# A strip without building counts first, preparation moved to the second strip, one-hots made five steps ahead

## The diff under test

Strip 0 no longer carries the counts of strip 1. These are issued in one piece on TensorE and ScalarE at the last step of strip 0; VectorE's one-hots for them stand at step 0 of strip 0. The preparation that stood at steps of strip 0 (bounds, splitting of weights, degrees, totals) stands at steps of strip 1, and with it the comparison of keys, which stood in the norm of batch 6. The first two jobs move from slots 54 and 63 to slots 85 and 94, the first chunk of layer 0 from slot 60 to slot 92. One-hots stand five steps ahead of their counts, in a ring of 6 pairs instead of 4; the messages' ring has 16 places instead of 17. In the preparation ahead of strip 0 the magnitudes of the weights are taken in batch 5 instead of 3, in the second room of the count matrix, and their sums stand behind all of strip 0's counts on TensorE.

```diff
-HOTS = 4
+HOTS = 6
-RING = 17
+RING = 16
-CHUNKS_FROM, CHUNKS_TO = [60] + [36] * (LAYERS - 1), SLOTS - 22
+CHUNKS_FROM, CHUNKS_TO = [NT + 43] + [36] * (LAYERS - 1), SLOTS - 22
-LEAD, LEAD_AT = 6, 3
-WEIGHTS_AT, DEGREES_AT, TOTALS_AT = (14, 24), (22, 27), 40
+LEAD, LEAD_AT = 6, [CHUNKS_FROM[0] - 10] + [3] * (LAYERS - 1)
+HOT_LEAD = 5
+WEIGHTS_AT, DEGREES_AT, TOTALS_AT, FIRST_JOB_AT = (10, 14), (20, 24), 30, NT + 36
...
+    if layer == 0:
+        due[0:2] = [(FIRST_JOB_AT, 0), (FIRST_JOB_AT, 1)]
...
+def hots_at(slot):
+
+    first = NT if slot == NT else slot + HOT_LEAD
+    return [(ahead // NT + 1, g) for ahead in range(first, slot + HOT_LEAD + 1) for g in groups_at(ahead % NT)
+            if NT <= slot and ahead // NT + 1 < NS]
...
-                if strip.q == 0 and i == DEGREES_AT[0]:
+                if strip.q == 1 and i == DEGREES_AT[0]:
                     prep.count_from(pe)
...
-                if layer == 0 and strip.s < NS - 1:
+                if strip.q == 0 and i == NT - 1:
+                    for g in range(SG):
+                        self.count(pe, strip.next(), g)
+                elif layer == 0 and 0 < strip.s < NS - 1:
                     for g in groups_at(i):
                         self.count(pe, strip.next(), g)
...
-                if layer == 0 and strip.s < NS - 1:
+                if strip.q == 0 and i == NT - 1:
+                    for j in range(SG // 2):
+                        self.keep(act, strip.next(), j)
+                elif layer == 0 and 0 < strip.s < NS - 1:
                     for g in groups_at(i):
                         if g % 2:
                             self.keep(act, strip.next(), g // 2)
...
-                if layer == 0 and strip.s < NS - 1:
-                    for g in groups_at(i):
+                if strip.q == 0 and i == 0:
+                    for g in range(SG):
                         self.hot(dve, strip.next(), g)
+                if layer == 0:
+                    for s, g in hots_at(slot):
+                        self.hot(dve, Strip(0, s), g)
...
-                if strip.q == 0:
+                if strip.q == 1:
                     prep.late(dve, i)
...
-        self.w_abs = fast.hp[:, 0, NT - WL * LAYERS // D:].rearrange("p t c d -> p (t c d)").bitcast(F32)
+        self.w_abs = rooms[1][:, 0:2 * LAYERS * WL].bitcast(F32)
...
             if it == 3:
-                act.wait_ge(self.weights_in, 16)
-                nc.scalar.activation(self.w_abs, self.w_all, ACT.Abs).then_inc(self.abs_done, 1)
+                copy(2, sh.key_t, 8, 4)
+                copy(3, sh.key_t, 12, 1)
...
-            if it == 6:
-                copy(2, sh.key_t, 8, 4)
-                copy(3, sh.key_t, 12, 1)
+            if it == 5:
+                act.wait_ge(self.weights_in, 16)
+                nc.scalar.activation(self.w_abs, self.w_all, ACT.Abs).then_inc(self.abs_done, 1)
...
+            if it == 2:
+                windows(1)
...
-            if it == 5:
-                windows(1)
-            if it == 6:
-                compare()
...
-        if slot in (16, 20, 30, 33):
-            layer = (16, 20, 30, 33).index(slot)
+        if slot == 16:
+            dve.wait_ge(self.copied, 6)
+            for j in range(GD + 1):
+                last = nc.vector.tensor_scalar(self.cmp[:, j, :], sh.key_t[:], float(NT * j), None, ALU.is_ge)
+            last.then_inc(self.cmp_ready, 1)
+        if slot in (13, 18, 29, 31):
+            layer = (13, 18, 29, 31).index(slot)
             dve.wait_ge(self.w_hi, layer + 1)
```

More of the change, by code:

```diff
@@ L63 @@
 TOP = float(D) ** 0.5
-POOL_ADDS = False
-HOTS = 4
+HOTS = 6
 BATCH = 2
-RING = 17
+RING = 16
 HOT_RING = 8
@@ L699, in body @@
                     pe.wait_ge(prep.x_pieces, i // PT + 1)
-                if strip.q == 0 and i == DEGREES_AT[0]:
+                if strip.q == 1 and i == DEGREES_AT[0]:
                     prep.count_from(pe)
-                if strip.q == 0 and i == DEGREES_AT[1]:
+                if strip.q == 1 and i == DEGREES_AT[1]:
                     prep.place_degrees(pe)
-                if strip.q == 0 and i == TOTALS_AT:
+                if strip.q == 1 and i == TOTALS_AT:
                     prep.check_totals(pe)
@@ L765, in body @@
                     sums(Strip(layer, strip.s - 1) if strip.s else Strip(layer - 1, NS - 1))
-                if strip.q == 0 and i == WEIGHTS_AT[0]:
+                if strip.q == 1 and i == WEIGHTS_AT[0]:
                     prep.weights_high(act, (0, 1))
-                if strip.q == 0 and i == WEIGHTS_AT[1]:
+                if strip.q == 1 and i == WEIGHTS_AT[1]:
                     prep.weights_high(act, (2, 3))
@@ L915, in body @@
                 jobs(layer * SLOTS + slot)
-                if strip.q == 0:
+                if strip.q == 1:
                     prep.late(dve, i)
-                for c in (range(LEAD) if slot == LEAD_AT else [c + LEAD for c in chunks_at(layer, slot) if c + LEAD < CH]):
+                for c in (range(LEAD) if slot == LEAD_AT[layer] else [c + LEAD for c in chunks_at(layer, slot) if c + LEAD < CH]):
                     hot_chunk(layer, c)
@@ L1065, in __init__ @@
         self.cmp = work[:, 0:(GD + 1) * WC * P].rearrange("p (j g) -> p j g", j=GD + 1)
-        self.chunk_i = fast.sums_t[:].rearrange("p c k n -> p (c k n)")[:, 0:2 * CH].bitcast(I32)
-        self.chunk_base = fast.sums_g[:].rearrange("p c k n -> p (c k n)")[:, 0:2 * CH].bitcast(F32)
+        self.chunk_i = fast.sums_g[:].rearrange("p c k n -> p (c k n)")[:, 0:2 * CH].bitcast(I32)
+        self.chunk_base = fast.hot_dst[:].rearrange("p b n -> p (b n)")[:, 0:2 * CH].bitcast(F32)
         self.chunk_width = fast.root_t[:].rearrange("p b c k n -> p (b c k n)")[:, 0:2 * CH].bitcast(F32)
@@ L1186, in gpsimd @@
                                allow_small_or_imprecise_dtypes=True).then_inc(self.made, 1)
[L1187 to L1192, removed]
         pool.wait_ge(self.x_pieces, (PLACE_TILES.stop - 1) // PT + 1)
@@ L1217, in tensor @@
         turn(3, self.key[0], range(4, 8))
-        for g in range(SG // 2):
+        pe.wait_ge(self.key_ready, 2)
+        pe.wait_ge(self.copied, 4)
+        turn(2, self.key[1], range(0, 4))
+        turn(3, self.key[1], range(4, 5))
+        for g in range(SG):
             fast.count(pe, Strip(0, 0), g)
@@ L1223, in tensor @@
             layer = j // per
-            if j % (2 * per) == 0:
-                pe.wait_ge(self.copied, layer // 2 + 1)
             last = nc.tensor.matmul(self.banks[layer // 2][:, layer % 2 * D:(layer % 2 + 1) * D], sh.ones[:],
@@ L1228, in tensor @@
         last.then_inc(self.rows_done, 1)
[L1229 to L1234, removed]
     def count_from(self, pe):
@@ L1285, in high @@
             act.wait_ge(self.x_added, it + 1)
-            if it * PT + PT > NT - WL * LAYERS // D:
-                act.wait_ge(self.rows_done, 1)
             nc.scalar.activation(fast.hp[:, 0, self.batch(it), 0, :], self.x_t[:, self.batch(it)],
@@ L1389, in scale_and_add @@
                                     ALU.mult).then_inc(self.x_scaled, 1)
[L1390 to L1393, removed]
+            dve.wait_ge(self.x_scaled, it + 1)
+            nc.vector.tensor_tensor(xt, xt, self.gb[:, 1:2, :].to_broadcast([P, PT, D]),
+                                    ALU.add).then_inc(self.x_added, 1)
         def low(it):
@@ L1416, in windows @@
                 nc.vector.tensor_scalar(key, rel, float(NT), float(NT * P), ALU.mult, ALU.min).then_inc(self.key_ready, 1)
[L1418 to L1422, removed]
         find_starts()
@@ L1459, in late @@
             link(nc.vector.tensor_tensor(sh.chunk_dst[:], self.chunk_i, self.chunk_base, ALU.subtract))
-        if slot == 4:
+            link(nc.vector.tensor_tensor(self.inside, sh.chunk_dst[:], self.chunk_width, ALU.is_lt))
+            link(nc.vector.scalar_tensor_tensor(out=self.inside, in0=sh.chunk_dst[:], scalar=0.0, in1=self.inside,
+                                                op0=ALU.is_ge, op1=ALU.mult))
+            link(nc.vector.tensor_reduce(self.chunk_total[:], self.inside, AX_X, ALU.add))
+        if slot == 3:
             dve.wait_ge(self.vec_in, 16)
@@ L1466, in late @@
                                          ALU.max))
-        if slot == 6:
+        if slot == 5:
             dve.wait_ge(self.rows_done, 1)
@@ L1471, in late @@
                                              self.banks[b].rearrange("p (l d) -> p l d", l=2), AX_X, ALU.max))
-        if slot == 8:
+        if slot == 7:
             bound, unscale, scale = self.bound[:, 1:4], self.unscale[:, 1:4], fast.scale[:, 1:4]
@@ L1483, in late @@
             link(nc.vector.reciprocal(scale, unscale))
-        if slot == 10:
+        if slot == 9:
             link(nc.vector.tensor_scalar_max(self.w_max[:], self.w_max[:], 1e-20))
@@ L1489, in late @@
             nc.vector.reciprocal(self.w_scale[:], self.w_unscale[:]).then_inc(self.scales_done, 1)
-        if slot == 12:
+        if slot == 11:
```

(7 more changed lines are left out.)

## What the kernel has to compute

```python
def conv(h, src, dst, Wl, b, Wr):
    agg = segment_sum(h[src], dst, 6250)
    deg = segment_sum(ones, dst, 6250)
    return (agg / maximum(deg, 1)[:, None]) @ Wl.T + b + h @ Wr.T

h = relu(layernorm(x) * gamma + beta)
x = layernorm(x + conv(h, src, dst, W_l, b_l, W_r))
y = relu(conv(x, src, dst, W1l, b1l, W1r))
y = relu(conv(y, src, dst, W2l, b2l, W2r))
out = layernorm(x + conv(y, src, dst, W3l, b3l, W3r))
```

## The kernel as it stood

| what | value |
|---|---|
| time before, median of 3 runs | 2053.78 us (2053.4 to 2059.83) |
| the profiled execution: its own time, its span | 2053.59 us, 2051.8 us |
| granted TensorE clock, mean | 0.982 |
| PE busy | 1908.0 us, 93% |
| DVE busy | 1058.7 us, 52% |
| ACT busy | 473.9 us, 23% |
| POOL busy | 1311.6 us, 64% |
| four matmuls of one aggregate step, in the chain of waits, at the full clock | 0.44 us |
| one pair of groups on DVE (L607 and L610), mean of one each | 353 and 284 ns |
| one copy of two groups on ACT (L595), mean | 497 ns |

### Profiler output for the unedited kernel

The page is one execution under the profiler, slowest core; times in us unless marked ns, Lnnn a source line. Parts: engine busy times, 40 slices in busy tenths (PEclk is TensorE's granted clock), DMA queues, the critical chain, the costliest instruction groups (busy, mean ns, idle before and its releaser), DMA issues.

```text
span 2051.8 us, 54180 instructions
## 1 busy us (share of the span) xinstructions
PE 1908.0 (93%) x22424; PEld 1704.6 (83%) x22424; DVE 1058.7 (52%) x3845; ACT 473.9 (23%) x949; POOL 1311.6 (64%) x1351
## 2 busy tenths in 40 slices
PE   0469999999999799999999899999999999999998
PEld 0258888888888689999999799999999898999997
DVE  8887777777876433333343233433343244444444
ACT  4645444545453100101111000100111011111111
POOL 3037766766664277777774477777773677777771
PEclk9789999999999999999999999999999999999999
DMA  8137557557567566566665556666664676776772
GB/s 276 54 130 247 179 185 242 182 188 249 183 213 250 185 210 244 190 242 247 222 203 213 208 183 243 242 207 225 243 224 161 223 249 216 249 260 224 239 260 60
DMA packets 136176, 433.50 MB, mean 211 GB/s; under 512 B 28128, under 2 KB 85088, under 8 KB 128000
## 3 DMA queue, kind: packets, MB, share of 16 engines
q1 hardware_dynamic: 72528, 256.80, 33.4%
q0 software_dynamic: 63408, 173.23, 27.4%
HBM read 342.17 MB, written 87.75 MB: 210 GB/s over the span
## 4 chain that ended last, share of the span: by engine, by line
PE 83%; DVE 8%; DMA 5%; ACT 2%; issue 1%; POOL 1%; SPq 0%; DVEq 0%; ACTq 0%
PE f_ps_agg L674 57%; PE f_ps_proj L643 12%; PE f_ps_gather L662 8%; PE f_ps_build L584 4%; DMA f_res<-in_x_dram 2%; PE f_ps_root L623 2%; DMA f_msg<-f_h_dram,chunk_src 2%; DVE f_hot_key L607 1%; DVE f_hot_lo L610 1%; ACT f_a L595 1%; ACT f_hp L1280 1%; DMA f_res<-f_x_dram 1%; DVE f_hp L1388 1%; DVE f_hp L1392 0%; DVE p_stats L1371 0%
## 5 line engine op out<-in xcount | busy, mean ns | idle before, releaser
L797 POOL DMA_INDIRECT f_msg<-f_h_dram,chunk_src x1308 | 1275.9, 975 | 617.2 <-issue 298.1
L674 PE MATMUL f_ps_agg<-f_a,f_hp 128*128 128x256 f16 x11760 | 1538.1, 273 | 0.0
L674 PEld LDWEIGHTS f_ps_agg<-f_a,f_hp 128*128 128x128 f16 x11760 | 1052.2, 98 | 101.8
L810 DVE TENSOR_SCALAR f_hot_dst<-iota,chunk_dst 128x82 f16<-128x82 f16 (+38 forms) x1308 | 324.6, 260 | 319.7 <-PE f_ps_gather L662 308.8
L662 PE MATMUL f_ps_gather<-f_hot_dst,f_msg 128*128 128x83 f16 (+40 forms) x6432 | 397.6, 187 | 18.2 <-DMA f_msg<-f_h_dram,chunk_src 16.7
L662 PEld LDWEIGHTS f_ps_gather<-f_hot_dst,f_msg 128*128 128x128 f16 x6432 | 356.7, 97 | 46.0 <-issue 21.2
L595 ACT ACTIVATE f_a<-f_ps_build 128x392 f16<-128x392 f32 x480 | 237.2, 497 | 258.5 <-PE f_ps_build L584 247.6
L584 PE MATMUL f_ps_build<-f_hot_key,f_hot_lo 128*128 128x196 f16 x960 | 201.2, 256 | 76.7 <-DVE f_hot_lo L610 61.8
L828 DVE SCALAR_TENSOR_TENSOR f_y<-f_ps_proj,f_c_sum,vec 128x256 f32<-128x256 f32 x196 | 94.5, 482 | 340.4 <-PE f_ps_proj L643 340.3
L735 ACT ACTIVATE f_root_t<-f_ps_root 128x512 f16<-128x512 f32 x196 | 116.5, 595 | 563.6 <-PE f_ps_root L623 563.5
L584 PEld LDWEIGHTS f_ps_build<-f_hot_key,f_hot_lo 128*128 128x128 f16 x960 | 90.5, 99 | 115.6 <-issue 44.2
(11 more groups left out here) (120 smaller groups left out, 711.7 us busy)
## 6 DMA issues: line engine op xcount, KB each, us to landing
f_a<-f_a_dram SPq DMA_DIRECT2D x45, 3136.0 KB
f_a_dram<-f_a SPq DMA_DIRECT2D x15, 3136.0 KB
f_msg<-f_h_dram,chunk_src POOLq DMA_INDIRECT x1308
f_h_dram<-f_hp SPq DMA_DIRECT2D x147, 128.0 KB
f_hp<-in_x_dram SPq DMA_DIRECT2D x7, 896.0 KB, 13.9
f_h_dram<-f_hp SPq DMA_DIRECT2D x7, 896.0 KB
f_res<-in_x_dram SPq DMA_DIRECT2D x49, 128.0 KB
f_x_dram<-f_res SPq DMA_DIRECT2D x49, 128.0 KB
```

The source lines that it names most:

```text
L674: last = nc.tensor.matmul(self.ps_agg[:, strip.slot, k, :], self.hp[:, strip.layer % 2, h, part, k * P:(k + 1) * P], self.a_sb[:, strip.sl ...
L797: pool.indirect_dma_start(out=self.msg[:, m % RING, :], out_offset=None, in_=self.h_dram[layer], in_offset=bass.IndirectOffsetOnAxis(ap=sh ...
L810: nc.vector.tensor_scalar(self.hot_dst[:, m % HOT_RING, 0:CHUNK_WIDTH[c]], sh.iota[:, 0:CHUNK_WIDTH[c]], sh.chunk_dst[:, c:c + 1], None, A ...
```

## On the chip

The kernel now needs 1.0% less time.

The kernel after takes 2034.33 us (2032.61 to 2034.56), the kernel before 2053.59 us (both medians of four runs) on the same chip. The ratio is 0.9898, with a 95% interval of 0.9878 to 0.9918: faster by about 1.0%. The forecast was 2050 us and no change that counts. The profiled execution has a span of 2032.8 us at a mean granted clock of 0.984.

A forecast was written before the change was run, and what follows sets the result against it. From about 180 us TensorE's list sets the end, through strip 1's end and layer 0's stalls. Strip 1 +5, chunks +3, one-hot waits -11 sum to -3 us, no change that counts: 2050 us, range 2040 to 2062 us.

The forecast's parts named there:

- The gain of the lead in layer 0: TensorE in layer 0: nearly all of its 11.1 us of waits for one-hots gained back, one-hots standing five steps ahead.
- The 3.2 us on ScalarE stay: Layer 0: the 3.2 us on ScalarE remain after the change, unlike the waits for one-hots.
- Strip 0 bare, from 101 to 123 us, and a burst to 140 us: Front: 49 steps of 0.44 us take 21.5 us; strip 1's counts then take about 17 us, paced by ScalarE copies.
- Strip 1 bound by VectorE until 175 us, then held by the residual to near 194 us: Strip 1: about 21 us preparation, 12 us one-hots; residual at 190 to 194 us; ends near 194 us, 5 later.
- 16 chunks moved behind it cost 3 us: Behind strip 1: some 16 moved chunks of 0.2 us each add 3 us.
- The slower case: Residual lands as late as 200 us, VectorE cannot rebuild its lead, half of 11 us stays: 2062 us; slower chance 0.22.

## Review

### Why the prediction missed

The main cause of the measured outcome is the lead: making each one-hot on VectorE five steps before TensorE multiplies it. Put alone into the kernel before, it took 2018.1 us against 2055.2, 37 us less, and TensorE's waits for one-hots and copies in strips 2 to 13 (the strips of layer 0 behind the first two in which counts are built) were gone from the profile; the rest of the change alone took 2067.7 us, 12.5 us more. Together they made 2034.3 us. The forecast was 2050 us, within 0.3% of before.

- **The gain of the lead in layer 0: the step that failed, by its size.** The prediction took the 11.1 us that the profile lists as TensorE's wait for one-hots between 240 and 700 us as all that could be gained back. In strips 2 to 13 the lead alone gained 31.7 us, and 6 us more up to the end of strip 1. Part of the gap is the window: the longest such wait, 3.1 us, stood at 237.5 us, behind a wait of VectorE for a residual, and over exactly strips 2 to 13 the list holds 14.2 us for one-hots and 3.9 us for copies, 18.1 us in all. The rest is what the list does not show. It counts a wait only where it outlasts the modelled end of a matmul, some 0.16 us after the next one could start. Waits shorter than that do not appear and longer ones appear too short. In the kernel before, a count started 0.65 us after a step that takes 0.43 us, and the row showed no wait. The price stood in the profile of before all the same: over strips 2 to 13 the weight loads of the counts sat idle for 42.5 us (8.8 us with the lead), where the matmuls showed 18.6 us.
- **"The 3.2 us on ScalarE stay": wrong.** In strips 2 to 13 TensorE waits for neither VectorE's one-hots nor ScalarE's copies in the kernel after, nor with the lead alone. That a late one-hot had made the copies late is the likely reason; it was not isolated.
- **Strip 0 bare, from 101 to 123 us, and a burst to 140 us: right.** The last batch was done at 104.5 us (105 foretold), the strip ran from 99.6 to 121.2 us, the burst took 17 us, to 138.2 us.
- **Strip 1 bound by VectorE until 175 us, then held by the residual to near 194 us: the wrong path, and 5 us too late.** VectorE came through the preparation in 29 us, busy for 27.8 of them, and had split the last weights by 167.1 us (33 us were foretold, which from 140 us makes 173 and not 175); the comparison of keys took 2.59 us there and not 4.08. TensorE stood only 3.6 us in that time for ScalarE's copies, and never for a one-hot. The residual landed at 183.0 us after VectorE had stood 10.8 us for it, but with one-hots made ahead no wait of TensorE in this strip hangs on it. TensorE stood 7.4 us for the first gathered messages, whose gathers began at 168.2 us, right after the last weights were split, and from 179.3 to 186 us its clock was at 0.50. The prediction has neither. Strip 1 ended at 188.8 us, as before. Without the lead it ended at 194.9 us, with 10.0 us of TensorE's waits for one-hots in it: the time that was foretold holds for the kernel without the lead, and the sum left out the 6 us that the lead gives back there.
- **16 chunks moved behind it cost 3 us: right.** With the lead in both, strips 2 to 13 took 430.7 us with the move and 428.1 us without. (Without the lead they took 459.3 and 459.7 us.)
- **The end of layer 0: a term the sum did not have.** There the whole change gave back 12.25 us. The later start of the chunks shifts the job of tile 46 from slot 691 to 692, and its residual load from slot 685 to 686, behind a store and a load of 3136 KB each. It landed after 18.9 us, VectorE stood 13.3 us and TensorE 7.7 us (1.8 us before). TensorE also stood 4.5 us for gathered messages (3.0 before), and behind each of the two waits it ran at a granted clock of 0.50 for about 5 us, which made the busy time of nearly the same matmuls 4.9 us longer: 5.9, 1.5 and 4.9 us make up the 12.25. With all residual loads issued one slot earlier the kernel took 2029.3 us instead of 2034.3, and this stretch 66.4 us instead of 73.3. Why the messages came later was not tested.
- **The slower case, in which VectorE has no slack to rebuild its lead and half of the 11 us stays: no.** From 240 to 600 us TensorE was busy 359.59 of 360 us, with 4432 matmuls in the trace instead of 4128 (before: busy 347.18 us).

The sum with measured terms: 0.1 (to the end of strip 1) - 29.05 (strips 2 to 13, with the moved chunks in it) + 12.25 (end of layer 0) - 2.3 (later layers) = -19.0 us. Foretold were +5, -8 (the lead's 11 less the chunks' 3), 0 and 0.

### What to carry to other kernels

A wait that repeats at every step is priced by the starts of instructions, or by the idle time in front of the weight loads, not by the idle time that a profile lists before pipelined matmuls: here the list held 18.1 us of a gain of 31.7, and the single row used in the forecast 11.1. In an engine that works through its list in order, move the feeding instruction ahead of the ones that wait for others; a deeper ring without that was worth nothing (2067.3 against 2067.7 us). A wait of the feeding engine for a transfer is then also covered: before, the strip with such a wait (4.9 us, for a residual) took 7.7 us more than with the lead, the other eleven 2.2 us more in the mean. And when the parts of a change can be separated, time them apart: the half that paid here was 37 us, and the other half took 16 us of it back, some 5 us of it through a transfer that slipped by a single slot behind 6 MB. A stall of TensorE can cost more than its own length: at the end of layer 0, 7.4 us more of waiting came with 4.9 us of slower matmuls behind it.

### What the runs showed of the hardware

The burst of counts lets TensorE work in pieces of four matmuls, 0.74 us at first, with gaps of 0.2 us, and the granted clock fell in it, at about 125.5 us; the pieces then took 0.90 us. The stretches of the kernel after, from the burst on (length, then busy time and count of PE, PEld, DVE, ACT, POOL, granted clock, DMA share, GB/s):

```profile
121.00:138.00 17.00, 13.19 (x66) 4.14 (x64) 15.98 (x63) 14.05 (x32) 0.00 (x0) 0.64 0.00 1
138.00:150.00 12.00, 9.45 (x68) 7.61 (x68) 11.17 (x40) 5.90 (x11) 0.00 (x0) 0.80 0.00 1
150.00:160.00 10.00, 8.73 (x145) 7.93 (x146) 9.94 (x29) 6.48 (x12) 0.00 (x0) 1.00 0.01 2
...
180.00:185.00 5.00, 3.92 (x23) 2.67 (x22) 1.97 (x10) 0.99 (x2) 3.78 (x5) 0.50 0.88 302
```

In the first of them PE counts as busy for 13.19 of 17 us, and PEld for 4.14 us: 66 short matmuls. The clock was at its lower level (1.2 GHz, 0.5 in this column) from about 125.5 us to about 143 us (0.51 and 0.52 on either side of 138 us), so for most of that stretch and for the first steps of strip 1: the step at 138.18 us took 1.04 us, where a step at 2.4 GHz shows 0.60 us. So the steps behind a burst that is paced by another engine can run slow too. Whether strip 1 ended later by it is not shown, as TensorE stood 2.7 us for a copy a little later, to 150.3 us. The last row is the same after TensorE had stood 6.3 us for the first gathered messages: the clock is at 0.50 for the whole of it.
